# Start of a four-layer graph network on one core: seven tile loads held back by landings, one feature piece split later, more identity matmuls, low products two tiles behind

**Trace summary.** How to read it: one execution, slowest core, us unless ns; L and a number is a source line. 1 busy time by engine, 2 the same in 40 slices (tenths; PEclk the granted TensorE clock), 3 DMA queues, 4 the chain that set the end, 5 groups by cost and what they waited for, 6 DMA issues and landing times.

```text
span 1104.0 us, 15513 instructions
## 1 busy us (share of the span) xinstructions
PE 1095.4 (99%) x5012; PEld 912.4 (83%) x5012; DVE 1045.2 (95%) x1430; ACT 914.8 (83%) x1326; POOL 35.6 (3%) x29
## 2 busy tenths in 40 slices
PE   8999999999999999999999999999999999999998
PEld 6888888888888888888888888888888888888886
DVE  7999998999899999989989899999989999999986
ACT  7999998789878588878787788888888988987774
POOL 3000000000000000000000011121100000000000
PEclk9999999999999999999999999999999999999999
DMA  9999999999998999999999999999999999999993
GB/s 352 408 409 407 404 409 381 354 393 409 348 372 327 337 409 409 409 404 381 337 370 402 385 322 372 371 371 358 362 393 343 376 366 351 377 373 410 378 340 121
DMA packets 113984, 408.40 MB, mean 370 GB/s; under 512 B 12656, under 2 KB 14192, under 8 KB 113904
## 3 DMA queue, kind: packets, MB, share of 16 engines
q1 hardware_dynamic: 113472, 405.85, 96.2%
q10 hardware_dynamic: 432, 1.57, 0.4%
HBM read 405.27 MB, written 2.10 MB: 369 GB/s over the span
## 4 chain that ended last, share of the span: by engine, by line
PE 97%; issue 1%; POOL 1%; DMA 0%; DVE 0%; ACT 0%; ACTq 0%; POOLq 0%
PE bank L836 62%; PE bank L853 31%; PE bank L881 4%; POOL act_raw L402 1%; DMA x_sb<-in_x_dram 0%; PE bank L871 0%; PE bank L873 0%; DVE zt L812 0%; DVE x_sb L817 0%; PE bank L913 0%; DVE act_raw L609 0%; DVE zt L594 0%; ACT h_hi L459 0%; DVE h_lo L623 0%; ACT prod_t L570 0%
## 5 line engine op out<-in xcount | busy, mean ns | idle before, releaser
L588 DVE TENSOR_TENSOR a_lo<-raw,a_hi 128x1024 fp32r<-128x1024 f32 x560 | 657.4, 1217 | 28.2 <-ACT a_hi L431 15.5
L836 PE MATMUL bank<-a_hi,h_hi 128*128 128x512 f32 x1388 | 431.9, 392 | 0.0
L853 PE MATMUL bank<-a_lo,h_hi 128*128 128x512 f32 x1400 | 431.6, 390 | 0.2 <-DVE a_lo L588 0.2
L836 PE MATMUL bank<-a_hi,h_lo 128*128 128x512 f32 x1388 | 427.6, 389 | 0.0
L431 ACT ACTIVATE a_hi<-raw 128x1024 fp32r<-128x1024 f32 x368 | 373.6, 1055 | 55.3 <-PE bank L836 41.4
L853 PEld LDWEIGHTS bank<-a_lo,h_hi 128*128 128x128 f32 x1400 | 263.0, 188 | 55.7 <-DVE a_lo L588 1.0
L836 PEld LDWEIGHTS bank<-a_hi,h_lo 128*128 128x128 f32 x1388 | 260.5, 188 | 54.4
L836 PEld LDWEIGHTS bank<-a_hi,h_hi 128*128 128x128 f32 x1388 | 257.2, 188 | 51.2 <-ACT a_hi L433 0.4
L433 ACT ACTIVATE a_hi<-raw 128x1024 fp32r<-128x1024 f32 x186 | 195.6, 1054 | 18.4 <-DMA raw<-in_adj_dram 4.6
L588 DVE TENSOR_TENSOR a_lo<-acc,a_hi 128x1024 fp32r<-128x1024 f32 x144 | 170.6, 1216 | 3.2 <-ACT a_hi L431 0.9
L431 ACT ACTIVATE a_hi<-acc 128x1024 fp32r<-128x1024 f32 x144 | 145.8, 1056 | 15.7 <-PE bank L836 14.7
(11 more groups left out here) (90 smaller groups left out, 449.4 us busy)
## 6 DMA issues: line engine op xcount, KB each, us to landing
raw<-in_adj_t_dram SPq DMA_DIRECT2D x493, 512.0 KB, 7.0
acc<-in_adj_t_dram SPq DMA_DIRECT2D x144, 512.0 KB, 6.5
raw<-in_adj_dram SPq DMA_DIRECT2D x128, 512.0 KB, 8.7
out_dram<-x_sb SPq DMA_DIRECT2D x7, 256.0 KB, 6.4
raw<-in_adj_t_dram ACTq DMA_DIRECT2D x3, 512.0 KB, 7.8
x_sb<-in_x_dram SPq DMA_DIRECT2D x3, 512.0 KB, 9.7
x_sb<-in_x_dram SPq DMA_DIRECT2D x2, 128.0 KB, 6.4
x_sb<-in_x_dram SPq DMA_DIRECT2D x1, 256.0 KB, 10.0
```

Source lines behind the costliest of these rows:

```text
L588: dve.tensor_tensor(sub_lo_of(n), sub_raw(n), sub_hi_of(n).bitcast(F32), ALU.subtract).then_inc(sub_lo, 1)
L836: last = pe.matmul(bank[half][:, :], weights, sub_hi_of(n)[:, half * GW:(half + 1) * GW], start=start and weights is hi_w, stop=False)
L853: last = pe.matmul(bank[half][:, :], hi_w, sub_lo_of(n)[:, half * GW:(half + 1) * GW], start=False, stop=stop)
```

**Timings so far.**

| | before |
|---|---|
| time, median of 3 (lowest to highest) | 1105.87 us (1105.52 to 1105.96) |
| profiled execution, its own time / its span | 1105.77 us / 1104.0 us |
| busy: PE, DVE, ACT | 1095.4, 1045.2, 914.8 us |
| PE waits that the waits view lists from 0 to 60 us | 2.1 (ACT a_hi), 1.6 (POOL ident), 0.5 (ACT h_hi), 0.2 (DVE a_lo) |
| granted TensorE clock 7 to 8, 8 to 9, 9 to 12, 12 to 13 us | 1.00, 0.84, 0.50, 0.95 |
| DMA from 5 to 10 us / from 10 to 15 us | 325 / 410 GB/s |
| identity matmuls | 20 records for 10 matmuls, from 1.61 us on, 4.23 us |
| tile loads in the first 32 us, SyncE, issue to landing | median 9.6 us |
| tile loads, SyncE, whole run, issue to landing | medians 6.5 to 8.7 us |

**Reference program.**

```python
h = relu(layernorm(x))
x = x + (adj / deg_row) @ h @ W_in + (adj.T / deg_col) @ h @ W_out
h = relu(layernorm(x))
x = x + silu(adj @ silu(adj @ h @ W + b) @ W + b)
h = relu(layernorm(x))
x = x + relu((normalised (adj + I)) @ h @ W + b)
h = relu(layernorm(x))
x = x + relu((normalised (adj + I)) @ (h @ W) + b)
```

**Patch.** SyncE's loads of tiles 3 to 9 each wait until the third tile in front has landed, and tile 4 is now issued by SyncE. The high and low split of feature piece 3 comes after tile 16 instead of tile 14. There are 17 identity matmuls ahead of the products instead of 10. The low products of a tile, before made beside its own high products for tiles 0 to 2 and one tile behind from then on, are one behind up to tile 3, two behind for tiles 5 to 19 and one behind again after tile 20, which makes up the difference.

```diff
-    LO_BEHIND = 3
-    WARM = 10
+    TWO_BEHIND = (4, 20)
+    WARM = 17
...
-        FIRST_HI = {4: 1, 10: 2, 14: 3}
+        FIRST_HI = {4: 1, 10: 2, 16: 3}
...
-        FIRST_LO = {4: 1, 10: 2, 14: 3, 47: 4, 59: 5, 67: 6, 75: 7, 89: 8, 98: 9}
+        FIRST_LO = {4: 1, 10: 2, 16: 3, 47: 4, 59: 5, 67: 6, 75: 7, 89: 8, 98: 9}
...
-        BY_ACT = (0, 2, 4)
+        BY_ACT = (0, 2)
+        IN_FLIGHT = 3
...
             for n in range(RAWS):
                 if n not in BY_ACT:
+                    if n >= IN_FLIGHT:
+                        sp.wait_ge(tile_in[raw_place[n - IN_FLIGHT]], 16)
                     load(n)
                 if n in (1, 4):
                     load_x(1 if n == 1 else 2)
...
-                if n > LO_BEHIND:
+                if n == TWO_BEHIND[1]:
+                    lo_products(n - 2)
+                if TWO_BEHIND[0] < n < TWO_BEHIND[1]:
+                    lo_products(n - 2)
+                elif n > 0 and n != TWO_BEHIND[0]:
                     lo_products(n - 1)
-                if n < LO_BEHIND:
-                    lo_products(n)
```

**After the run.** The edit hardly moved the run time (+0.41%).

The changed kernel takes 1110.40 us (median of 6, 1109.26 to 1111.50) against 1105.86 us (median of 6, 1105.52 to 1106.04) for the kernel before: 4.5 us more, a ratio of 1.0041 with a 95% interval of 1.0031 to 1.0051. The profiled execution took 1109.68 us with a span of 1107.7 us, 3.7 us longer than the span of before. The time of one run also scatters more, over 2.2 us where it was 0.5 us.

The account below looks back on a forecast made before the run. PE was taken to bound the kernel without gaps after the first 35 us. Piece 3's gain and the low pair's loss cancel; tile 1 (0.33 us) and first features (0.5 us) sooner give about 0.8 us less: 1105.0 us, range 1103.4 to 1106.3.

Parts of the forecast that it names:

- the fewer loads in flight: At the start, tile 1 should land 0.33 us sooner and the first features perhaps 0.5 us sooner.
- starvation of ScalarE: At the start, three loads in flight open tile 11's gate some 2.5 us later, 1108.3 us; chance of slower 0.07.
- the delay of tile 8: In the starvation case, tile 8 comes two rounds of 7 us after 8.7 us, at about 22.7 us.
- GpSimd's feature piece 2 in that place: Before tile 11, its cast stands behind piece 2's split, which waited for GpSimd; PE waits 0.37 us at 24.66 us.
- what the start loses reaches the end: After the first 35 us PE bounds the kernel without gaps, so gains or losses at the start reach the end.
- TensorE's lost clock at the start: Clock at 0.50 from 9 to 12 us; seven more identity matmuls may avoid it, but PE then waits longer at tile 11.
- another way to faster: At the start, PE's lost clock counting in full: some 1.6 us more gone, 1103.4 us; chance of over 0.2% faster 0.14.
- The two terms that were to cancel: At the start, 0.45 us gained by moving feature piece 3 against 0.46 us lost by one more low pair behind tile 11's gate.

**Why the prediction was wrong.**

The prediction was 1105.0 us and the kernel took 1110.4 us. **The main cause is the landing waits of the tile loads.** With them alone put into the old kernel it took 1110.03 us against 1106.02 us; with them alone taken out of the changed kernel it took 1106.36 us, a ratio of 1.0000 (0.9991 to 1.0009).

- **The failed step: the fewer loads in flight were counted for what they bring and not for what they hold back.** The sum took 0.33 us for tile 1 landing sooner and an estimated 0.5 us for the first features, and left starvation of ScalarE out: it stood aside as a way to slower with a chance of 0.07 and a time of 1108.3 us. Tile 1 did come in time, but the features came only 0.18 us sooner. ScalarE was 0.64 us ahead at 11.37 us. Then it stopped 4.4 us in all for tiles 4, 5, 8, 9 and 10, and tile 11 began on TensorE at 27.81 us instead of 24.66 us.
- **Why three are too few.** Tiles 3 to 9 took 4.3 to 7.6 us from issue to landing. TensorE takes 1.36 us for a tile at the full clock (six products of some 0.227 us), so three tiles in flight keep up only while they land within some 4.1 us (an estimate from these two figures). DMA fell to 223 GB/s from 16 to 20 us, where it had been 410. With five in place of three, all else as changed, it was back at 387 to 415 GB/s from 8 to 32 us, and the kernel took 1105.72 us. The old profile had figures for this: a median of 9.6 us to landing for SyncE's tiles in the first 32 us, where the prediction reckoned with 7 us. Both were taken with more tiles in flight and so are likely to overstate the need, but even the fastest tile of the first 30 us, the first one of all, took 4.3 us, and SyncE's fastest took 7.5 us.
- **The waits hold more than seven tiles.** SyncE issues in order, so tile 10 went out at 18 us, though its place was free at about 9.5 us. The prediction priced only the delay of tile 8, which it put at 22.7 us. Tile 8 was cast at 20.86 us, and it was tile 10, cast at 25.09 us, that held up tile 11. The prediction had GpSimd's feature piece 2 in that place; GpSimd was done with it at 24.17 us, some 1 us later than before, and ScalarE got to it only at 26.15 us, behind tile 10.
- **The loss isn't given back.** TensorE has no gaps from 32 to 40 us or from 100 to 1090 us in either kernel (and 0.27 us in between in the changed one alone), so what the start loses reaches the end, as the prediction said.
- **TensorE's lost clock at the start doesn't count: this step held.** Without the waits, 17 identity matmuls keep the granted clock at 1.00 from 8 to 16 us (0.50 from 9 to 12 us before), and TensorE then waits 0.52 us instead of 0.37 us at tile 11, which there stands behind GpSimd's feature piece. Without the waits, ten and 17 identity matmuls gave 1105.92 and 1106.36 us, so the 1.6 us that the prediction put on the clock as another way to faster didn't appear. With the waits, the low clock only moved to 18 to 21 us (0.50), behind 1.77 us without work; TensorE had caught up by 26.30 us, where it waited for tile 10.
- **The two terms that were to cancel: the gain held, the loss is consistent with the time.** The stop of 0.45 us behind feature piece 3 is gone, and by the spacing of the low products one more pair costs the 0.46 us that offset it. The pair wasn't tried alone; without the waits no gain or loss is left that could be measured.

The Trainium skill, "DMA: Bandwidth & Descriptors", section "Rules for kernel authors", advises issuing a transfer early and waiting for it late, so that its fixed cost overlaps. The traces agree that issuing early pays: the kernel before, whose early loads wait for no landing, moved 404 to 417 GB/s from 8 to 24 us, and the changed one 223 to 330. How much of that is the fixed cost no run here shows.

Still open is why tiles 5 and 6 took 7.6 us with only three tiles and a feature piece in flight, and why busy DMA engines moved less then (a share of 0.96 and 330 GB/s from 12 to 16 us, against 1.03 and 417 before). Open too is whether tile 4 issued by SyncE has a share of its own; it wasn't tried alone, but is part of the kernel without waits, which lost nothing that could be measured.

**What to carry to other kernels.**

Before holding a load back until an earlier one has landed, multiply the tiles in flight by the time in which one tile is used, and compare that with the time from issue to landing. Here three tiles gave 4.1 us against the 4.3 to 7.6 us of the tiles held back, and some 4 us were lost; five gave 6.8 us against 6.3 to 9.0 us, and no loss could be measured. So the product is a rough guide, not a sharp limit. The old trace's fastest transfer in the same stretch (4.3 us) and its median in a full queue (9.6 us) frame the time to landing roughly: with three in flight and nothing else changed, single tiles took 3.7 to 8.5 us. Count everything that stands behind the wait in the issuing engine's order, not only the tiles that the wait names. An engine's pace in front of a stop that another engine sets is worth nothing until that stop moves: the clock kept at 1.00 from 8 to 16 us brought no time here.

**What the runs showed of the hardware that was not expected.**

Identity matmuls of the same number don't always take the same time. Seventeen of them, from the timelines of the changed kernel, of the one without waits and of the one with five tiles in flight, one execution each, all in stretches whose granted clock reads 1.00:

```profile
1.61 6.90 PE L924 MATMUL bank<-ident 128*128 128x128 f32 x34 [1.61 <-POOL ident L398]
```

```profile
1.61 5.39 PE L921 MATMUL bank<-ident 128*128 128x128 f32 x34 [1.61 <-POOL ident L395]
```

```profile
1.61 6.68 PE L924 MATMUL bank<-ident 128*128 128x128 f32 x34 [1.61 <-POOL ident L398]
```

They end between 7.0 and 8.5 us, so in these three executions different numbers would have bridged the time to the first tile. By stretches of 1 us all three ran 6 or 7 records per us from 2 to 4 us. From 5 to 6 us the kernel without waits ran 11, and the other two still 6; these two rose, to 8 and 10, only from 7 to 8 us. The granted clock reads 1.00 all through and doesn't show the step, and no run here shows what sets its moment.

Three tiles of 512 KB in flight do not fill the DMA here: the share was 0.87 from 8 to 12 us and 0.70 from 16 to 20 us. And a share near 1 is not yet the full rate: from 11 to 12 us the changed kernel moved 266 GB/s at a share of 1.01, and the kernel before 391 GB/s at 1.06.
